# A running maximum over the relations of a four-head relational attention layer

### Which function is being tuned?

```python
def rgat_conv(x, W, q, k, b, src, dst, etype, heads, out_ch, n_nodes):
    xr = jnp.einsum('nd,rdf->rnf', x, W)
    oi = xr[etype, dst]
    oj = xr[etype, src]
    qi = oi @ q
    kj = oj @ k
    alpha = jax.nn.leaky_relu(qi + kj, NEG_SLOPE)
    m = jax.ops.segment_max(alpha, dst, num_segments=n_nodes)
    e = jnp.exp(alpha - m[dst])
    z = jax.ops.segment_sum(e, dst, num_segments=n_nodes)
    a = e / (z[dst] + EPS)
    msg = (a[:, :, None] * oj.reshape(-1, heads, out_ch)).reshape(-1, heads * out_ch)
    out = jax.ops.segment_sum(msg, dst, num_segments=n_nodes)
    return out + b
...
h = rgat_conv(x, W1, q1, k1, b1, src, dst, edge_type, HEADS1, OUT1, n)
h = jax.nn.elu(h)
out = rgat_conv(h, W2, q2, k2, b2, src, dst, edge_type, HEADS2, OUT2, n)
```

### Which lines change?

In layer 5 each relation has its own maxima, limits and tiles, against the maximum over the relations so far, and from relation 1 on the old sums are multiplied by exp(old maximum - new maximum) when the new ones are added. The score product of relation r+1 moves behind the feature products of relation r; the limits are turned behind the feature products and the slices of layer 6, not ahead of them. All 18 slices of layer 6 are loaded ahead of mask 1, and mask 2 follows the counts of relation 1. Score rows, and the Exp tiles that lay in the mask's buffer, move to free parts of two other buffers (named by `hl_f` and `Pl_f`). The other layers keep the old order.

```diff
--- before.py
+++ after.py
...
@@ -723,16 +728,19 @@
                         q = [(z, rz, k) for z, rz in early_at(l, 0) for k in range(K)]
                         for z, rz, k in q[:4]:
                             load_q(z, rz, [k])
-                        load_mask(1)
-                        for z, rz, k in q[4:6]:
-                            load_q(z, rz, [k])
-                        load_mask(2)
-                        for z, rz, k in q[6:]:
-                            load_q(z, rz, [k])
+                        if l.i == 5:
+                            for z, rz, k in q[4:]:
+                                load_q(z, rz, [k])
+                            load_mask(1)
+                        else:
+                            load_mask(1)
+                            load_mask(2)
                     elif l.i > 0 and l.att is not None:
                         load_mask(0)
                 else:
                     load_counts(r)
+                    if l.i == 5 and r + 1 < l.R:
+                        load_mask(r + 1)

         def load_bias(sp, key, name):

@@ -759,6 +767,8 @@
         def mask_free(l, r):
             if r > 0:
                 return agv.after((l.i, "A", r - 1, l.H - 1, T - 1))
+            if l.i == 6:
+                return agv.after((5, "A", REL - 1, L[5].H - 1, T - 1))
             p = [z for z in L[:l.i] if z.att is not None][-1]
             return pl_after((p.i, p.R - 1, p.H - 1, T - 1))

@@ -941,9 +951,17 @@
                                       start=k == 0 and n == 0, stop=k == K - 1 and n == 2)
                 m.then_inc(*done.at(("col", l.i, r, c)))

+        def score_rows(l, r):
+            if l.i == 5:
+                return hl_f[:, 2304:2304 + N]
+            return rows[:, (r % 2) * N:(r % 2 + 1) * N]
+
         def col_act(a, l, r):
-            m1, slot = col_width(l), r % 2
-            if r > 1:
+            m1 = col_width(l)
+            if l.i == 5 and r > 0:
+                a.wait_ge(*bcg.after(("as", l.i, r - 1, l.H - 1)))
+                a.wait_ge(*done.after(("acT", l.i, r - 1)))
+            elif r > 1:
                 a.wait_ge(*bcg.after(("as", l.i, r - 2, l.H - 1)))
                 a.wait_ge(*done.after(("acT", l.i, r - 2)))
             elif l.i > 0:
...
@@ -1111,6 +1131,39 @@
                 v.scalar_tensor_tensor(Rc[:, r, 1, :, 0:H], ac[:, r, :, H:2 * H], -SLOPE, mm[:, :, 0:H], ALU.mult,
                                        ALU.add).then_inc(*agv.at((l.i, "R", r)))

+
+        scale_in = sig("kept_share_exponent")
+        scale_out = sig("kept_share")
+
+        def m_running_dve(v, l, r):
+            H = l.H
+            score_d = ac[:, r, :, H:2 * H]
+            v.wait_ge(*agv.after((l.i, "A", r, H - 1, T - 1)))
+            v.tensor_tensor(mt[:, :, 0:H], Am[:, r, :, 0:H], score_d, ALU.add).then_inc(*agv.at((l.i, "q", r)))
+            v.wait_ge(*agv.after((l.i, "q", r)))
+            v.scalar_tensor_tensor(mt[:, :, 0:H], mt[:, :, 0:H], SLOPE, mt[:, :, 0:H], ALU.mult, ALU.max).then_inc(
+                *agv.at((l.i, "l", r)))
+            v.wait_ge(*agv.after((l.i, "l", r)))
+            if r == 0:
+                v.tensor_copy(mm[:, :, 0:H], mt[:, :, 0:H]).then_inc(*agv.at((l.i, "m", r)))
+            else:
+                v.tensor_tensor(Am[:, r, :, 0:H], mm[:, :, 0:H], mt[:, :, 0:H], ALU.max).then_inc(*agv.at((l.i, "new", r)))
+                v.wait_ge(*agv.after((l.i, "new", r)))
+                v.tensor_tensor(keep[:, r, :, 0:H], mm[:, :, 0:H], Am[:, r, :, 0:H], ALU.subtract).then_inc(*scale_in.at(r))
+                v.wait_ge(*scale_in.after(r))
+                v.tensor_copy(mm[:, :, 0:H], Am[:, r, :, 0:H]).then_inc(*agv.at((l.i, "m", r)))
+            v.wait_ge(*agv.after((l.i, "m", r)))
+            v.tensor_scalar(mt[:, :, 0:H], mm[:, :, 0:H], NEG / 100, -NEG, ALU.is_lt, ALU.mult).then_inc(*agv.at((l.i, "no edge", r)))
+            v.wait_ge(*agv.after((l.i, "no edge", r)))
+            v.tensor_tensor(mt[:, :, 0:H], mt[:, :, 0:H], mm[:, :, 0:H], ALU.add).then_inc(*agv.at((l.i, "limit", r)))
+            v.wait_ge(*agv.after((l.i, "limit", r)))
+            v.tensor_tensor(Rc[:, r, 0, :, 0:H], mt[:, :, 0:H], score_d, ALU.subtract)
+            v.scalar_tensor_tensor(Rc[:, r, 1, :, 0:H], score_d, -SLOPE, mt[:, :, 0:H], ALU.mult, ALU.add).then_inc(
+                *agv.at((l.i, "R", r)))
+
+        def keep_act(a, r):
+            a.wait_ge(*scale_in.after(r))
+            a.activation(keep[:, r, :, :], keep[:, r, :, :], ACT.Exp).then_inc(*scale_out.at(r))

         def lin_pe(pe, l, r, jobs):
             pe.wait_ge(*xT_whole(l.turn))
@@ -1248,6 +1301,8 @@
         def n1_row(l, r, h, s):

             i = ((r * l.H + h) * T + s) % 4
+            if l.i == 5 and i >= 2:
+                return (hl_f[0:Q, 2304 + N:2304 + 2 * N], Pl_f[0:Q, 2304:2304 + N])[i - 2]
             return ttile(i)[0:Q, :] if i < 2 else spare[:, (i - 2) * N:(i - 1) * N]

         def s_par(l, r, h, s):
@@ -1374,6 +1429,14 @@
                         v.tensor_copy(tok[:, d, c0:c0 + w], ps[0:Q, 0:w]).then_inc(*frees(key, agr, (l.i, r, d, part)))
                     else:
                         v.wait_ge(*agr.after((l.i, r - 1, d, part)))
+                        if l.i == 5:
+                            part_kept = keep[:, r, d, part:part + 1]
+                            v.wait_ge(*scale_out.after(r))
+                            v.scalar_tensor_tensor(dn[:, d, den:den + 1], dn[:, d, den:den + 1], part_kept, ps[0:Q, w:w + 1],
+                                                   ALU.mult, ALU.add)
+                            v.scalar_tensor_tensor(tok[:, d, c0:c0 + w], tok[:, d, c0:c0 + w], part_kept, ps[0:Q, 0:w],
+                                                   ALU.mult, ALU.add).then_inc(*frees(key, agr, (l.i, r, d, part)))
+                            continue
                         if has_den:
                             v.tensor_tensor(dn[:, d, den:den + 1], dn[:, d, den:den + 1], ps[0:Q, w:w + 1], ALU.add)
                         v.tensor_tensor(tok[:, d, c0:c0 + w], tok[:, d, c0:c0 + w], ps[0:Q, 0:w], ALU.add).then_inc(
@@ -1444,10 +1507,24 @@
             turn_pe(pe, l.turn, turn_ready[l.turn])
             if l.att is not None:
                 for r in range(l.R):
-                    if r < 2:
+                    if r < (1 if l.i == 5 else 2):
                         col_pe(pe, l, r)
             for r in range(l.R):
                 jobs = [(t, hf) for t in range(T) for hf in range(2)]
+                if l.i == 5:
+                    lin_pe(pe, l, r, jobs[:1])
+                    if r == 0:
+                        acT_pe(pe, l, 0)
+                    lin_pe(pe, l, r, jobs[1:])
+                    if r + 1 < l.R:
+                        col_pe(pe, l, r + 1)
+                        acT_pe(pe, l, r + 1)
+                    for z, rz in early_at(l, r):
+                        wq_pe(pe, z, rz)
+                    for w in range(2):
+                        turnrow_pe(pe, ("R", w, l.i, r), Rc[:, r, w, :, :], w, l, agv.after((l.i, "R", r)))
+                    agg_pe(pe, l, r)
+                    continue
                 def limits():
                     for w in range(2):
                         turnrow_pe(pe, ("R", w, l.i, r), Rc[:, r, w, :, :], w, l, agv.after((l.i, "R", r)))
@@ -1488,12 +1565,21 @@
             if l.i == 5:
                 split_act(a, l, 0)
             if l.att is not None:
-                for r in range(min(2, l.R)):
+                for r in range(1 if l.i == 5 else min(2, l.R)):
                     col_act(a, l, r)
             for r in range(l.R):
                 jobs = [(t, hf) for t in range(T) for hf in range(2)]
                 ahead = 0 if r > 0 else l.before if l.att is not None else 2 * T
-                if r == 0:
+                if l.i == 5:
+                    ahead = 2 * T
+                    for t, hf in jobs:
+                        lin_act(a, l, r, t, hf)
+                        if r == 0 and (t, hf) == (0, 0):
+                            acT_act(a, l, 0)
+                    if r + 1 < l.R:
+                        col_act(a, l, r + 1)
+                        acT_act(a, l, r + 1)
+                elif r == 0:
                     for t, hf in jobs[:ahead]:
                         lin_act(a, l, r, t, hf)
                         if l.att is not None and (t, hf) == (0, 0):
@@ -1505,7 +1591,12 @@
                             acT_act(a, l, 2)
                 for z, rz in early_at(l, r):
                     wq_act(a, z, rz, lambda: [])
-                if l.att is not None:
+                if l.i == 5:
+                    if r > 0:
+                        keep_act(a, r)
+                    for w in range(2):
+                        turnrow_act(a, ("R", w, l.i, r), w, l, [bcg.after(("R2", l.i, r - 1, l.H - 1))] if r > 0 else [])
+                elif l.att is not None:
```

(40 more changed lines are left out.)

### What did one profiled run look like?

How to read it: one execution, slowest core, us unless ns; L and a number is a source line. 1 busy time by engine, 2 the same in 40 slices (tenths; PEclk the granted TensorE clock), 3 DMA queues, 4 the chain that set the end, 5 groups by cost and what they waited for, 6 DMA issues and landing times. The chain is left out here.

```text
span 2124.2 us, 26983 instructions
## 1 busy us (share of the span) xinstructions
PE 1679.5 (79%) x9628; PEld 1588.8 (75%) x9628; DVE 1275.9 (60%) x2451; ACT 927.8 (44%) x1614; POOL 390.2 (18%) x470
## 2 busy tenths in 40 slices
PE   7788488777599962999999088999966998679962
PEld 6778488776598862888888087999966887479961
DVE  6887547378743352889888744561647467444365
ACT  6687336344333322777776022323226444333311
POOL 0000031240212412000000511301203230233310
PEclk9999669798698975999999588986957999689985
DMA  5100120100201007999997301124140201112100
GB/s 166 31 16 1 62 80 1 49 23 16 67 1 60 17 0 275 329 368 374 367 371 284 108 7 34 52 78 132 61 134 15 60 16 39 58 45 60 49 1 36
DMA packets 97364, 209.24 MB, mean 99 GB/s; under 512 B 29893, under 2 KB 44411, under 8 KB 97232
## 3 DMA queue, kind: packets, MB, share of 16 engines
q1 hardware_dynamic: 85622, 180.98, 25.4%
q0 software_dynamic: 7200, 21.07, 2.7%
q10 hardware_dynamic: 4410, 5.47, 0.8%
HBM read 182.87 MB, written 24.60 MB: 98 GB/s over the span
## 5 line engine op out<-in xcount | busy, mean ns | idle before, releaser
L1124 PE MATMUL bank<-Wh,xTh 128*125 128x384 f32 x660 | 225.2, 341 | 1.8 <-DVE xTl L615 1.8
L1124 PE MATMUL bank<-Wl,xTh 128*125 128x384 f32 x660 | 223.8, 339 | 0.0
L1124 PE MATMUL bank<-Wh,xTl 128*125 128x384 f32 x660 | 223.8, 339 | 0.0
L325 PE MATMUL bank<-bc 125*125 125x313 bf16 (+1 forms) x1200 | 177.3, 310 | 41.1 <-DVE bc L370 28.7
L1316 PE MATMUL bank<-h_full,P_full 125*125 125x194 f32 x1000 | 178.2, 340 | 38.6 <-DVE P_full L1286 11.3
L1316 PEld LDWEIGHTS bank<-h_full,P_full 125*125 125x125 f32 x1000 | 171.4, 195 | 45.5 <-issue 21.6
L325 PEld LDWEIGHTS bank<-bc 125*125 125x125 bf16 x1200 | 166.3, 143 | 51.7 <-DVE bc L370 31.9
L1078 DVE CUSTOM_DVE_ANT_0 tmp<-mask,bc 125x625 f32<-125x625 bf16 x125 | 117.4, 939 | 103.4 <-POOL bc L1055 55.7
L913 POOL TENSOR_TENSOR Wl<-Wraw,Wh 128x768 fp32r<-128x768 f32 x66 | 128.1, 1965 | 211.2 <-ACT Wh L895 176.3
L1055 POOL PARTITION_BROADCAST bc<-rows x75 | 83.3, 1110 | 377.7 <-ACT rows L1027 133.1
L801 PEld LDWEIGHTS bank<-att,tmp 128*128 128x128 f32 x720 | 135.5, 291 | 10.3 <-ACT tmp L857 10.3
(11 more groups left out here) (431 smaller groups left out, 4165.7 us busy)
## 6 DMA issues: line engine op xcount, KB each, us to landing
Wraw<-in_L_gnn_W_dram SPq DMA_DIRECT2D x102, 384.0 KB, 3.7
Wraw<-in_L_ffn_up_w_dram SPq DMA_DIRECT2D x39, 384.0 KB, 5.2
expert_rows_h<-in_L_ffn_up_w_dram SPq DMA_DIRECT2D x38, 384.0 KB, 4.9
expert_rows_l<-in_L_ffn_down_w_dram SPq DMA_DIRECT2D x28, 512.0 KB, 6.0
Wraw<-in_L_ffn_down_w_dram SPq DMA_DIRECT2D x27, 512.0 KB, 6.1
expert_rows_h<-in_L_ffn_down_w_dram SPq DMA_DIRECT2D x27, 512.0 KB, 6.1
expert_rows_l<-in_L_ffn_up_w_dram SPq DMA_DIRECT2D x35, 384.0 KB, 5.5
bc<-in_L_ffn_down_w_dram SPq DMA_DIRECT2D x20, 512.0 KB, 6.1
```

What stands on the lines that cost most here:

```text
L325: m = pe.matmul(jobs[t][0:Q, 0:w], hot_d[:, g % RING, t * Q:(t + 1) * Q], hot_s[:, g % RING, 0:w], start=first, stop=g == g1)
L1124: m = pe.matmul(ps[0:Q, 0:HD], s_[:, k, t * Q:(t + 1) * Q], m_[:, k * D + hf * HD:k * D + (hf + 1) * HD], start=k == 0 and n == 0, stop=k ...
```

### How long did it take before?

| | before |
|---|---|
| median of 3 runs | 2123.01 us |
| profiled execution's own time | 2125.94 us |
| its span in the profile | 2124.2 us |
| PE busy | 1679.5 us (79%) |
| DVE busy | 1275.9 us (60%) |
| ACT busy | 927.8 us (44%) |
| POOL busy | 390.2 us (18%) |
| mean granted clock of TensorE | 0.859 |

### What happened to the run time?

Slower: a run takes 1.0% more time than it did.

| | before | changed |
|---|---|---|
| median | 2124.17 us (4 runs) | 2146.77 us (4 runs) |
| ratio, 95% interval | | 1.0104 [1.0072, 1.0135] |
| span of the profiled execution | 2124.2 us | 2142.8 us |
| mean granted clock | 0.859 | 0.855 |

A forecast was written before the change was run, and what follows sets the result against it. TensorE was taken to set the pace in the four-head layer. Terms: -16.5 - 5.5 + 5.5 + 1 + 17 - 3 + 6 = +4.5 us, less about 1 us for the last layer's earlier mask: 2126.5 us, range 2112 to 2141.

The forecast's parts named there:

- Pauses of 17 us: Ahead of aggregations 1 and 2, limits are turned, copied, broadcast and made into the first tile behind the products: 8.5 us, twice.
- 6 us for the aggregations: Aggregations 1 and 2, without prepared tiles and at a lower clock after the pause, take 3 us more each.
- 3 us back for a turn: In relations 1 and 2 the turn of the limits ahead of the feature products goes, saving 1.5 us each.
- the wait for a slice: Amid layer 6's 18 weight slices, TensorE's wait behind the masks goes: 16.5 us saved, slice clock staying near 0.59.
- the score product that leaves the stretch ahead of the slices: 36 products leave the stretch before aggregation 0, saving 5.5 us, and return behind relation 1's feature products with about 1 us extra.
- the rescaling: In the sums of relations 1 and 2 on VectorE: nearly the price of the sum it replaces, no term in the total.
- VectorE's maxima between the relations: 20 maxima per relation, 0.89 us each, and small steps fit beside 32 us of feature products and cost nothing.
- The rival that was named: Uninterrupted slices at full clock: about 40 us become 24, time 2110.5 us; faster by over 0.2% had chance 0.33.
- its 22 us of gains ahead of it: Before the end of aggregation 0: 16.5 us from the slice wait and 5.5 us from the score product leaving.

### Why was the prediction wrong?

It forecast 2126.5 us (range 2112 to 2141), 3.5 us more than before. The kernel takes 2146.77 us, 22.6 us more than the 2124.17 us measured with it: the sign was right, the size was not.

**The main cause of the measured outcome is that the limits of relations 1 and 2 come late.** When they are turned only behind the feature products, TensorE has no aggregation product for 9 and 8 us, and then aggregates at 0.87 to 0.92 of the clock where it had 1.00. The kernel before with this part alone took 2143.7 us against 2122.0 us (ratio 1.0085 [1.0052, 1.0118], 18 us), with the maxima untouched. Turning the limits two feature jobs earlier in the changed kernel took 18.6 us off again, of which the traces show about 10 in the stretches that this touches.

**This cost was foreseen; what failed are the terms beside it.** Pauses of 17 us, 6 us for the aggregations and 3 us back for a turn make 20 us, and the late limits alone measured 18. The prediction then took off 16.5 us for the wait for a slice and 5.5 us for the score product that leaves the stretch ahead of the slices, and put the rescaling at nothing. Of the 5.5 us nothing came; of the 16.5 us the trace of the changed kernel shows 10.9, and the new load order alone measured 12; the aggregations took 12.4 us more, not 6. With late limits and the new load order together in the kernel before (2130.3 us, ratio 1.0044 [1.0018, 1.0070]) everything else in the change, which the forecast put at about nothing, costs another 13 us.

Point by point, with what the two traces show:

- The pauses ahead of aggregations 1 and 2 were put at 17 us more than before. They are 10.1 and 8.8 us for 0.6 and 0.6, 17.7 us more. Right.
- The aggregations behind them were to take 6 us more, with relation 0's as the measure. They take 12.4 us more (47.7 and 39.6 us for 40.5 and 34.4). Most of this is the late limits' own: with them alone, and plain sums, the two took 47.3 and 38.1 us, 10.5 us more. The rest comes from a step that failed: the rescaling was held to have nearly the price of a sum. But a sum of 192 columns went from 346 to 408 ns and one of a denominator from 146 to 210 ns, and TensorE waits for VectorE to empty its banks in these stretches. Aggregation 2 takes 39.6 us with rescaling and 38.1 without, in every trace with late limits. Without the rescaling the changed kernel took 2137.8 us for 2146.8 us (ratios 1.0065 [1.0037, 1.0093] and 1.0104 [1.0072, 1.0135]), which isn't clear of the noise.
- The wait for a slice was counted at its full length, 16.5 us. The slices became only 10.9 us shorter in this trace, in which they ran at 0.50 of the clock from 1560 to 1580 us. But their length varies by itself. Uninterrupted slices took 57.8, 57.9, 55.4, 51.9 and 51.9 us in five traces, at 0.58 to 0.66 of the clock; interrupted ones 68.7, 67.9 and 67.5 us with waits of 16.5, 11.8 and 9.1 us, which leaves 52.2, 56.1 and 58.4 us of work. Both kinds cover the same range. The load order alone gave 12 us (ratio 0.9942 [0.9911, 0.9972], that is 6 to 19 us). So the term was too large for this trace; that a wait is in general worth less than its length is not shown.
- The score product of relation 2 was to give 5.5 us back ahead of the slices and to cost them again in relation 1. It cost them (in relation 1 products and pause together took 6.4 us more than with late limits and the new load order alone), but ahead of the slices nothing came back: from the copy of the first turned nodes to the copy of the first slice there are 55.7 us before and 55.4 after, and in three more kernels without this product there 55.1 to 60.9. The step that failed is that TensorE alone sets the length of this stretch. It now reached the first feature job before GpSimd had split the weights: the job took 6.7 us for 3.3, with 2.4 us of waits (2.3 to 5.7 us in those three), and the clock from 1492 to 1496 us was 0.76 where it had been 1.00. The waits of the changed kernel there (total, times, longest):

```profile
PE bank L1177 <- POOL Wl L923: 2.4, 3, 1.0
```

- VectorE's maxima between the relations were held to cost nothing in relation 1 or 2. Right: the limits of relation 1 were ready at 1669.7 us and the products ended at 1680.9.
- The rival that was named, slices at full clock without the pause (2110.5 us), didn't come: TensorE was busy for 57.6 of 58 us and had 0.58 of the clock. The Trainium skill, page "TensorE: Matmul & The Clock Gate", section "HAM oscillation — how this bites in real kernels", advises for products with few rows to do all the work of a tile ahead of a wait for a DMA, so that TensorE keeps its clock. Here the wait was taken away and the clock stayed low, so by these traces taking a wait away is not enough for this kind of work.

The traces let the parts be told apart, as the stretch from the end of aggregation 0 to the end of aggregation 2 differs by 3 us at most between kernels that do the same in it. It takes 143.8 us before, and 143.8 with the load order alone; 163.3 and 166.1 with late limits; 170.4 with the score product there as well; 174.4 in the changed kernel and 171.6 in the one with the wait for a slice put back, which both rescale too; and 164.0 with the limits turned earlier. So of the 30.6 us that this stretch gained about 20 to 22 are the late limits, about 6 the score product, and 1 to 4 the rescaling. The forecast had 26.5 us for all of it, which is near; its 22 us of gains ahead of it are where most of the miss lies. Of the 13 us by which the changed kernel lies above the one with late limits and the new load order, the last two thus explain about 7 to 10. The score product was not measured by itself, and what is left can't be told from the scatter, in which the kernel before alone spans 2110 to 2139 us.

### What carries over to other kernels?

A chain of small steps that is ready early costs nothing; the same chain behind the last product of a stretch is paid in full, and the tiles that could have been made meanwhile with it, on every turn of the loop. Before a dependency is moved closer to its use, ask what the engines prepare during the stretch that it crosses. Work that leaves a stretch gives nothing back where the next step there waits for another engine; look up when that engine is done before the gain is counted. A wait that goes may be worth less than its length if the clock of the work around it isn't steady, and an operation priced at "nearly the same" has to be read from the rows if its engine empties the banks that TensorE waits for.

### What did the runs show of the hardware?

- TensorE, busy without a break on turned 128x128 slices and products of two columns, had 0.58 to 0.66 of the clock on the mean over 52 to 58 us, that is mostly the level of 1.2 GHz. The feature products ahead of them, as busy (27.98 of 28 us from 1500 to 1528 us before), had 1.00, the level of 2.4 GHz.
- The same 18 slices, without a wait, took 51.9 to 57.9 us in five traces: their clock differed from trace to trace (0.58 to 0.66 of full).
- On VectorE the product-and-sum with a scalar of each partition and a bank took 408 ns where the plain sum took 346 ns (125x192), and 210 ns for 146 ns on one column.
